# Two GpSimd jobs given to VectorE and ScalarE at the ends of the FP4 blocks, tiles finished ahead of the threshold, and a new order for the first expert slots

## The chip, the core and the metric

One core of a Trainium2 chip runs the whole program. Its engines work side by side and wait for each other through semaphores: TensorE (PE, matmuls; PEld is its weight load), VectorE (DVE), ScalarE (ACT), GpSimd (POOL) and SyncE (SP, which issues DMAs). The metric is device time in microseconds (us). The kernel before took 769.46 us (median of 3 runs, 768.16 to 769.58).

## The reference, cut to what matters

Two layers of a gated network over 2048 tokens (16 tiles of 128) of width 512, four residual additions in a row:

```
x = x + tanh(g_xattn[0]) * experts(layernorm(x), token ids, ctx)    # stage 1: four experts, each token uses one
x = x + tanh(g_ffn[0])   * rmsnorm(fp4_ffn(layernorm(x)))           # stage 2: gate, up, silu, down; FP4 weights
x = x + tanh(g_xattn[1]) * (fp8(layernorm(x)) @ fp8(ctx) + mask)    # stage 3
x = x + tanh(g_ffn[1])   * ternary_ffn(layernorm(x))                # stage 4: weights rounded to -1, 0, 1
fp8(v):      scale = 448 / max|v|;  clip(v * scale) rounded to fp8, / scale
ternary(w):  scale = mean|w| + eps; clip(round(w / scale), -1, 1)
```

What stages 3 and 4 need is prepared while stage 2 runs: the mean magnitude of each of the three ternary matrices and their rounding, the largest entry of the context and its rounding to FP8, and for each finished tile of stage 2 its mean, variance and largest distance from the mean.

## The kernel before, in words

Every engine has its own program, written out by hand in the order in which it runs; an instruction that waits holds all that stands behind it on its engine.

**Stage 1** sorts the tokens by expert into 19 slots of 128 (`stage1`, L115). GpSimd gathers the rows of a slot with an indirect DMA (`gather`, L305) and computes the first guess of the inverse deviation (`guess`, L319). VectorE takes the statistics (`statistics`, L574), normalises (`normalise`, L621) and splits off a low part (`low_part`, L597) after ScalarE has made the high one (`high_part`, L368). TensorE transposes both (`transpose_x`, L459), multiplies with the gate matrix (z, L480), and two steps later with the down matrix. Beside it FP4 words come in by SyncE's queue in 19 chunks (`load_words`, L257, which starts when the rows of slot 0 have come, L265), VectorE shifts and masks them (`shift_and_mask`, L603) and ScalarE turns them into weights (`words_to_weights`, L406). VectorE's list for the first slots stands at L650 to L658; from L659 on it is a loop over steps. In the step before slot 0's hidden layer the list reads: statistics of slot 2, low part of slot 1, shift and mask of chunk 0, normalisation of slot 2. `keep_busy` (L108) is a row of matmuls whose result nobody reads.

**Stage 2** (`stage2`, L710) runs four blocks of four tiles. In a block TensorE computes 11 gate and up products of 512 tokens in four quarters each (`pair`, L1116); ScalarE scales quarters 0 and 2 (`scale_gate`, `scale_up`, L1005, L1010), VectorE quarter 1 (`scale_both`, L1238), and GpSimd splits the hidden layer into two halves of 16 bits (`hidden`, L917). Then come the four down products, one for each tile (`down`, L1142; 33 matmuls a tile). Between them stand the transposes of the next block's tiles (L1107) and one small matmul that sums the lanes of a ternary matrix's magnitudes (L1193, it stands in the middle of the second tile's down product, and TensorE waits there for VectorE's `all_sums`, L1253). The accumulator of tile n+2 is that of tile n, so the third down product waits until VectorE has added the first tile to the residual (`finish`, L1339; semaphore x2_done).

At the end of a block VectorE has this list (L1432 to L1456): normalise two tiles of the next block, quantise one piece of context (from block 1 on), `all_sums`, `threshold` (L1257), round piece 0 of a ternary matrix (`round_piece`, L1285: `find_below` and `find_above`), then for each of three tiles the mean square (`mean_square`, L1335, which waits for ScalarE's `square`, L1038), `finish`, a normalisation, `reach` (L1355) and more rounding. `finish` waits in turn for GpSimd's power (`rms`, L926), and `reach` for GpSimd's centring of the finished tile (`centre`, L930). A piece of context takes four VectorE instructions (`context_exponent`, L1312, and `context_magic`, L1323) and a subtraction on GpSimd (`context`, L943). Which piece goes to which block is set by QUANTISED (L79): none in block 0, piece 0 and 1 at the ends of blocks 1 and 2, pieces 2 and 3 inside block 3, and 4 to 7 between the tiles at its end (L1414 to L1430). The scale of the context is made inside block 1 (`context_scale`, L1299) from a matmul at L1182. SyncE loads the pieces in the order of LOADS (L787) into five slots, each when the piece five places earlier has been read.

**Stages 3 and 4** follow, tile by tile (from L1459); the change does not touch them.

Of the kernel before, what the change touches and what calls it, by code (L numbers as in the profile page):

```python
# [22 lines left out]
P = 128  # L23
# [50 lines left out]
LIMITS = (4, 11, 14)  # L74
# [4 lines left out]
QUANTISED = (((), ()), ((), (0,)), ((), (1,)), ((2, 3), (4, 5, 6, 7)))  # L79
EXPONENT_AT = ((), (), (), (7, 9))  # L80
# [5 lines left out]
SPARE_1, SPARE_2, SPARE_MAX, SPARE_CONTEXT, SPARE_TILES, SPARE_LAST = 10, 18, 10, (8, 8), (8, 9), 6  # L86
# [28 lines left out]
def stage1(core, scope, x, tok, ctx_t, packed, scales, gu_scales, g_xattn, g_ffn, rows):  # L115
# [134 lines left out]
    def _(sp):  # L250
# [14 lines left out]
        sp.wait_ge(gathered[0], 16)  # L265
# [17 lines left out]
    def _(pool):  # L283
# [45 lines left out]
        gather(1)  # L329
        guess(0)  # L330
        gather(2)
# [104 lines left out]
    def _(pe):  # L436
# [32 lines left out]
        for i in STEPS:  # L469
# [3 lines left out]
            if (s := slot_of(i, 0)) is not None:  # L473
                z_expert = expert_of(s)
                if s == 0:
                    pe.wait_ge(c_lo_done, E)
# [25 lines left out]
    def _(dve):  # L502
# [149 lines left out]
        statistics(0)  # L652
        split_context(2)
        normalise(0)
# [3 lines left out]
        normalise(1)  # L658
        for i in STEPS[2:]:  # L659
# [9 lines left out]
            if (s := slot_of(i, 2)) is not None:  # L669
                low_part(s)  # L670
# [39 lines left out]
def stage2(core, scope, x, rows, staged):  # L710
# [43 lines left out]
    free_tiles = xt[:, BLOCKS % 2].rearrange("p a k t -> p (a k t)").bitcast(F32)  # L754
    context_buffers = [(scaled_magic[:, 0, :], scaled_magic[:, 1, :]), (free_tiles[:, 0:PIECE], free_tiles[:, PIECE:2 * PIECE])]
# [6 lines left out]
    ps_limit = ps_u[:, 1, 0:P]  # L762
# [27 lines left out]
    for b in range(BLOCKS):  # L790
# [5 lines left out]
        LOADS += [("quantise", CONTEXT, p) for p in QUANTISED[b][1]]  # L796
        if b < BLOCKS - 1:
            LOADS += [("round", b, p) for p in range(2)]
# [77 lines left out]
    def scaled_and_magic(p):  # L876

        return context_buffers[p % 2 if p in QUANTISED[BLOCKS - 1][0] + QUANTISED[BLOCKS - 1][1] else 0]

# [19 lines left out]
    def _(pool):  # L899
# [43 lines left out]
        def context(p):  # L943
            scaled, magic = scaled_and_magic(p)
            pool.wait_ge(quant, 3 * p + 3)
            pool.tensor_tensor(quantised(p), scaled, magic, ALU.subtract).then_inc(piece_quantised, 1)

# [11 lines left out]
        for b in range(BLOCKS):  # L959
# [4 lines left out]
            for f in range(F2):  # L964
# [5 lines left out]
                if f - 1 in EXPONENT_AT[b]:  # L970
                    context(QUANTISED[b][0][EXPONENT_AT[b].index(f - 1)])
# [3 lines left out]
            if last:  # L975
                context(QUANTISED[b][1][0])
            for t in range(BT - 1):
                rms(BT * b + t)
                if last:
                    context(QUANTISED[b][1][t + 1])  # L980
                centre(BT * b + t)
                if not last and t < 2:
                    low(b, t + 2)
                if not last:
                    for p in QUANTISED[b][1][t:t + 1]:
                        context(p)
# [4 lines left out]
    def _(act):  # L991
# [61 lines left out]
        for b in range(BLOCKS):  # L1053
# [11 lines left out]
            if last:  # L1065
                for t in range(BT):
                    square(b, t)
# [1038 lines left out]
```

## Time and profile before

| | us |
|---|---|
| median of 3 runs | 769.46 |
| the profiled execution | 769.39 |
| its span, first to last instruction | 767.6 |
| stage 1, about | 0 to 157 |
| stage 2, about | 168 to 518 |
| PE busy | 648.1 (84%) |
| DVE busy | 608.4 (79%) |
| ACT busy | 481.0 (63%) |
| POOL busy | 425.9 (55%) |

A row of the timeline reads: start (us from the span's start), duration, engine, line, operation, output <- inputs, shape, count; in brackets, how long the engine had been idle before it and which instruction ended that. The duration of a matmul of 512 columns is 0.38 us at the full granted clock and 0.63 us at half of it, and such matmuls start 0.22 or 0.43 us apart, as they overlap.

### The profile page before, as it was taken

How to read it: one execution, taken by the hardware profiler on the slowest of the kernel's cores; microseconds unless marked ns; L12 is line 12 of the kernel's file. 1: busy time of each engine (PE TensorE's matmuls, PEld its weight loads, DVE VectorE, ACT ScalarE, POOL GpSimd, SP SyncE). 2: the span in 40 equal slices, each digit the busy share in tenths (PEclk: the TensorE clock that was granted, in tenths of full speed). 3: DMA queues.
4: the chain of work that ended last, by engine and by line, in shares of the span. 5: the costliest groups of instructions: out<-in, count | busy, mean ns of one | idle time of the engine just before them, and what ended most of it. 6: DMA issues, size and time to landing. Idle time of an engine off the chain costs nothing. (4 is left out here: it accounts for less than half of the span.)

```text
span 767.6 us, 11576 instructions
## 1 busy us (share of the span) xinstructions
PE 648.1 (84%) x3397; PEld 299.9 (39%) x3443; DVE 608.4 (79%) x1054; ACT 481.0 (63%) x728; POOL 425.9 (55%) x513
## 2 busy tenths in 40 slices
PE   0599999837998799879997899656899999999997
PEld 0245555413334344433443344222344444444443
DVE  7688888626785779687778789984899999999874
ACT  5278877704975578456862485003587887878873
POOL 2556676413553356454655378553467778677640
PEclk9999999977999999999999999887999999999999
DMA  6655975138855411542034211001000000000001
GB/s 248 151 154 167 278 211 131 56 103 251 208 170 187 164 56 32 180 156 100 28 97 150 84 55 55 1 0 55 1 15 15 28 14 14 27 14 27 15 14 42
DMA packets 23654, 72.05 MB, mean 94 GB/s; under 512 B 3000, under 2 KB 4024, under 8 KB 22968
## 3 DMA queue, kind: packets, MB, share of 16 engines
q1 hardware_dynamic: 18712, 57.32, 23.9%
q0 software_dynamic: 4896, 14.16, 6.7%
q8 instruction: 24, 0.39, 0.2%
q14 instruction: 22, 0.18, 0.1%
HBM read 62.29 MB, written 9.18 MB: 93 GB/s over the span
## 5 line engine op out<-in xcount | busy, mean ns | idle before, releaser
L1113 PE MATMUL s_ps_gu<-s_xt,gu 128*128 128x512 f16 x352 | 137.6, 391 | 10.2 <-DVE s_ps_gu L1242 8.9
L1114 PE MATMUL s_ps_gu<-s_xt,gu 128*128 128x512 f16 x352 | 136.9, 389 | 0.0
L1154 PE MATMUL s_ps_gu<-down_hi,s_hh 128*128 128x512 bf16 x168 | 65.0, 387 | 16.1 <-DVE resid L1349 14.7
L1242 DVE TENSOR_TENSOR s_ps_gu<-s_ps_gu,gu_ratio 128x1024 f32<-128x1024 f32 x44 | 54.1, 1230 | 27.9 <-PE s_ps_gu L1114 27.8
L1007 ACT ACTIVATE s_ps_gu<-s_ps_gu,gu_ratio 128x512 f32<-128x512 f32 x88 | 58.1, 660 | 28.3 <-PE s_ps_gu L1114 28.2
L922 POOL CAST s_hh<-s_h 128x512 bf16<-128x512 f32 x44 | 39.8, 904 | 50.8 <-DVE s_h L1250 50.7
L1780 PE MATMUL s_ps_g<-tern,s_xqt 128*128 128x512 fp8e4 x256 | 66.5, 383 | 1.0 <-ACT s_xqt L1696 0.9
L1155 PE MATMUL s_ps_gu<-down_lo,s_hh 128*128 128x512 bf16 x173 | 66.9, 387 | 0.4
L1156 PE MATMUL s_ps_gu<-down_hi,s_hl 128*128 128x512 bf16 x172 | 66.6, 387 | 0.2
L1780 PE MATMUL s_ps_u<-tern,s_xqt 128*128 128x512 fp8e4 x256 | 66.5, 383 | 0.0
L1113 PEld LDWEIGHTS s_ps_gu<-s_xt,gu 128*128 128x128 bf16 x352 | 34.9, 99 | 75.5 <-ACT s_ps_gu L1012 16.4
L1825 PE MATMUL s_ps<-tern,s_hqt 128*128 128x512 fp8e4 x256 | 57.9, 379 | 0.7 <-issue 0.7
L1012 ACT ACTIVATE s_ps_gu<-s_ps_gu,gu_ratio 128x512 f32<-128x512 f32 x88 | 58.0, 659 | 0.3 <-PE s_ps_gu L1114 0.2
L924 POOL TENSOR_TENSOR s_hl<-s_h,s_hh 128x512 f16<-128x512 f32 x44 | 53.4, 1215 | 3.6
L1889 DVE SCALAR_TENSOR_TENSOR s_h<-s_ps_u,s_up_scale,s_sg 128x512 f32<-128x512 f32 x64 | 47.8, 748 | 7.2 <-PE s_ps_u L1780 2.5
L1114 PEld LDWEIGHTS s_ps_gu<-s_xt,gu 128*128 128x128 bf16 x352 | 35.2, 100 | 33.0 <-issue 3.3
L934 POOL TENSOR_SCALAR s_centred<-resid,x_mean_var 128x512 f32<-128x512 f32 x15 | 26.8, 1785 | 35.9 <-DVE x_mean_var L1353 35.9
L1657 ACT ACTIVATE s_sg<-s_ps_g,s_gate_scale 128x512 f32<-128x512 f32 x64 | 43.3, 677 | 3.9 <-PE s_ps_g L1780 2.8
L2017 DVE TENSOR_SCALAR s_hq<-s_h,s_h_abs 128x1024 f32<-128x1024 f32 x32 | 42.5, 1369 | 1.5
L1020 ACT ACTIVATE s_sg<-s_ps_gu,gu_ratio 128x512 f32<-128x512 f32 x44 | 30.2, 687 | 15.8 <-PE s_ps_gu L1114 15.3
L1250 DVE SCALAR_TENSOR_TENSOR s_h<-s_ps_gu,gu_ratio,s_sg 128x512 f32<-128x512 f32 x44 | 32.8, 746 | 8.9 <-ACT s_sg L1020 8.3
L1894 DVE TENSOR_REDUCE s_h_abs<-s_h 128x1 f32<-128x1024 f32 x32 | 38.9, 1215 | 0.6
(289 smaller groups left out, 1597.5 us busy)
## 6 DMA issues: line engine op xcount, KB each, us to landing
stage<-staged SPq DMA_DIRECT2D x52, 512.0 KB, 4.1
s_last_slot<-staged SPq DMA_DIRECT2D x12, 512.0 KB, 4.1
tern<-packed SPq DMA_DIRECT2D x11, 512.0 KB
stage<-ctx_t SPq DMA_DIRECT2D x4, 1024.0 KB, 10.0
out<-resid SPq DMA_DIRECT2D x16, 256.0 KB, 2.0
resid<-x SPq DMA_DIRECT2D x3, 1024.0 KB, 11.5
resid<-rows_after_experts POOLq DMA_DIRECT2D x3, 1024.0 KB, 13.8
tern<-packed SPq DMA_DIRECT2D x8, 352.0 KB
```

The source lines that it names most:

```text
L924: pool.tensor_tensor(hl[:, f, :], h[:, n % HRING, :], hh[:, f, :], ALU.subtract).then_inc(hl_done, 1)
L1007: act.activation(ps_g[:, f % BANKS, :], ps_g[:, f % BANKS, :], ACT.Copy, scale=core.gu_ratio[:, f, k:k + 1])\
L1012: act.activation(ps_u[:, f % BANKS, :], ps_u[:, f % BANKS, :], ACT.Copy, scale=core.gu_ratio[:, F2 + f, k:k + 1])\
L1113: pe.matmul(bank, core.gu[:, cols], x_hi, start=(k == 0), stop=False, skip_group_check=True)
L1114: return pe.matmul(bank, core.gu[:, cols], x_lo, start=False, stop=True, skip_group_check=True)
L1154: pe.matmul(ps_y[t % 2], h_hi, core.down_hi[:, cols], start=(f == 0), stop=False)
L1155: pe.matmul(ps_y[t % 2], h_hi, core.down_lo[:, cols], start=False, stop=False)
L1156: mm = pe.matmul(ps_y[t % 2], h_lo, core.down_hi[:, cols], start=False, stop=(f == F2 - 1))
L1242: dve.tensor_tensor(ps_gu[:, f % BANKS], ps_gu[:, f % BANKS], ratio, ALU.mult).then_inc(scaled_by_dve, 1)
L1780: mm = pe.matmul(bank[c % 2][:], xqt[:, k, :], core.tern[:, matrix, k * I4 + c * D:k * I4 + (c + 1) * D], start=(k == 0), stop=(k == KT - 1))
L1825: mm = pe.matmul(ps_4[:], hqt[:, i // 8, (i % 8) * P:(i % 8 + 1) * P], core.tern[:, 2, i * D:(i + 1) * D], start=(i == 0), stop=(i == I4 / ...
L1889: dve.scalar_tensor_tensor(h[:, c, :], ps_u[c % 2][:], up_scale[:], sg[:, c % 2, :], ALU.mult, ALU.mult).then_inc(h_done, 1)
```

## The change

In words, by the parts that the diff touches:

- **Stage 1.** Slot 2 is gathered before GpSimd's guess for slot 0; the FP4 words begin to load when slot 1's rows have come; VectorE normalises slot 0 ahead of the split of context 2 and makes the low part of slot 1 straight after its normalisation; five matmuls whose result nobody reads stand ahead of TensorE's wait for the last context split.
- **Stage 2, context.** The subtraction is VectorE's (`context_rounded`), with one pair of buffers. Piece 0 is quantised at the end of block 0, 1 and 2 at the ends of blocks 1 and 2, 3 and 4 inside block 3 (4 is finished behind it), 5 to 7 between its last tiles. The scale is made at the end of block 0, from a matmul behind the first tile's transposes.
- **Stage 2, centring.** ScalarE takes the absolute distance from the mean of the first three tiles of each block; the fourth stays with GpSimd (VectorE for the very last).
- **Stage 2, order.** At the end of blocks 0 to 2 VectorE finishes the first tile and normalises the third of the next block ahead of `all_sums` and `threshold`; `find_below` and `find_above` of pieces 1 and 3 stand on either side of `mean_square`.

```
-LIMITS = (4, 11, 14)
+LIMITS = (8, 11, 14)
-QUANTISED = (((), ()), ((), (0,)), ((), (1,)), ((2, 3), (4, 5, 6, 7)))
-EXPONENT_AT = ((), (), (), (7, 9))
+QUANTISED = (((), (0,)), ((), (1,)), ((), (2,)), ((3, 4), (5, 6, 7)))
+EXPONENT_AT = ((), (), (), (7, 10))
...
-        sp.wait_ge(gathered[0], 16)
+        sp.wait_ge(gathered[1], 16)
...
         gather(1)
+        gather(2)
         guess(0)
-        gather(2)
         gather(3)
...
                 if s == 0:
+                    keep_busy(pe, ps_y[0][:], core.ident_f16[:], ..., SPARE_Z)      # SPARE_Z = 5
                     pe.wait_ge(c_lo_done, E)
...
         statistics(0)
+        normalise(0)
         split_context(2)
-        normalise(0)
         low_part(0)
         statistics(1)
         split_context(3)
         normalise(1)
+        low_part(1)
...
-            if (s := slot_of(i, 2)) is not None:
+            if (s := slot_of(i, 2)) is not None and i > -1:
                 low_part(s)
... GpSimd: context(p) and its calls are gone, and centre of the first three tiles
... ScalarE, behind square(b, t) and evacuate or high, for t = 0, 1, 2:
+        def centre(n):
+            act.wait_ge(out_var_done, n + 1)
+            if n > 0:
+                act.wait_ge(reach_done, n)
+            act.activation(centred[:], core.resid[:, n, :], ACT.Abs, scale=-1.0, bias=core.x2_mean_var[:, n, 0:1])
...
+            centre(BT * b)            # behind high(b, 2)
+            centre(BT * b + 1)        # behind high(b, 3)
             evacuate(b, 3)
+            centre(BT * b + 2)
             if b < BLOCKS - 2:
                 sum_part(b + 1, 3)
... TensorE
                 transposes(b, 0)
+                if b == 0:
+                    pe.wait_ge(diag_done, 1)
+                    pe.matmul(ps_lanes, core.ones[:], diag[:], start=True, stop=True).then_inc(limit_mm, 1)
... VectorE
+        def context_rounded(p):
+            dve.wait_ge(quant, 3 * p + 3)
+            dve.tensor_tensor(quantised(p), scaled, magic, ALU.subtract).then_inc(piece_quantised, 1)
... VectorE, the end of block 3
+                open_piece, *pieces = QUANTISED[b][0][-1:] + QUANTISED[b][1]
+                context_magic(open_piece)
+                context_rounded(open_piece)
+                context_exponent(pieces[0])
+                context_magic(pieces[0])
                 for t in range(BT - 1):
                     mean_square(BT * b + t)
+                    context_rounded(pieces[t])
                     finish(BT * b + t)
+                    if t + 1 < len(pieces):
+                        context_exponent(pieces[t + 1])
+                        context_magic(pieces[t + 1])
                     reach(BT * b + t)
... VectorE, the end of blocks 0 to 2, as it reads now
             normalise(b, 0)
             normalise(b, 1)
             if b == 0:
                 largest_of_lanes()
             else:
                 context_exponent(QUANTISED[b][1][0])
             mean_square(BT * b)
             if b > 0:
                 context_magic(QUANTISED[b][1][0])
             finish(BT * b)
             normalise(b, 2)
             if b == 0:
                 context_scale()
             else:
                 context_rounded(QUANTISED[b][1][0])
             all_sums(b)
             threshold(b)
             round_piece(b, 0)
             reach(BT * b)
             if b == 0:
                 context_exponent(...); context_magic(...); context_rounded(...)
             find_below(b, 1)
             mean_square(BT * b + 1)
             find_above(b, 1)
             finish(BT * b + 1)
             normalise(b, 3)
             round_piece(b, 2)
             reach(BT * b + 1)
             find_below(b, 3)
             mean_square(BT * b + 2)
             find_above(b, 3)
             finish(BT * b + 2)
             round_piece(b, 4)
             reach(BT * b + 2)
```

## Rows read from the trace of the kernel before

**Rows 1.** Timeline of all engines at the start of stage 1 (columns as above).
```profile
14.99 1.75 POOL L309 DMA_INDIRECT resid<-x,gather_i  x1 [0.30 <-issue]
...
21.98 1.02 POOL L309 DMA_INDIRECT resid<-x,gather_i  x1 [0.18 <-issue]
...
32.87 0.69 DVE L578 BATCH_NORM_STATS2 stats<-resid 128x6 f32<-128x512 f32 x1 [3.15 <-DMA resid<-x,gather_i]
...
35.80 1.06 ACT L411 ACTIVATE gu<-tern 128x1024 bf16<-128x1024 f16 x1 [5.41 <-DVE tern L611]
...
38.39 0.60 PE L454 MATMUL ps_z<-c_hi,xt 128*128 x1 [3.34 <-ACT xt L384]
```
**Rows 2.** Timeline at the end of block 0: TensorE, VectorE, ScalarE, GpSimd.
```profile
240.25 0.16 DVE L1255 TENSOR_REDUCE s_single<-s_part_abs 128x1 f32<-128x8 f32 x1 [5.11 <-ACT s_junk L1036]
...
240.55 0.30 PE L1193 MATMUL s_ps_gu<-s_single,ones 128*128 128x1 f32 x2
...
240.81 0.19 ACT L1044 ACTIVATION_READ_ACCUMULATOR s_junk<-s_ps_gu 128x1 f32 x1
...
241.41 0.75 DVE L1275 TENSOR_SCALAR s_below<-stage,s_w_half 128x1024 bf16<-128x1024 f32 x1
...
243.46 0.15 DVE L1337 TENSOR_SCALAR s_single<-s_single 128x1 f32<-128x1 f32 x1
...
244.28 0.22 DVE L1343 SCALAR_TENSOR_TENSOR s_single<-s_single 128x1 f32<-128x1 f32 x1 [0.67 <-POOL s_single L928]
...
244.98 0.75 DVE L1349 SCALAR_TENSOR_TENSOR resid<-s_ps_gu,s_single,resid 128x512 f32<-128x512 f32 x1
...
246.59 0.73 DVE L1224 TENSOR_SCALAR s_sg<-resid,s_mean_var,s_rs 128x512 f32<-128x512 f32 x1
...
248.67 0.69 DVE L1357 TENSOR_REDUCE x_reach<-s_centred 128x1 f32<-128x512 f32 x1 [1.35 <-POOL s_centred L934]
...
258.93 0.40 PE L1107 MATMUL s_ps_t<-ident_f,s_xh 128*128 128x128 f16 x4 [2.19 <-POOL s_xl L915]
...
269.60 0.39 PE L1113 MATMUL s_ps_gu<-s_xt,gu 128*128 128x512 f16 x1 [2.92 <-DVE s_ps_gu L1242]
```
**Rows 3.** Groups by line: a scaled ScalarE pass, a 512-wide VectorE subtraction.
```profile
L1671 ACT ACTIVATE s_u<-resid,s_x_shift,s_x_scale 128x512 f32 (+1 forms) x16 | 12.9, 807 | 14.0 <-DVE s_x_shift L1874 14.0
...
L1917 DVE TENSOR_TENSOR s_q<-s_u,s_magic 128x512 bf16<-128x512 f32 x3 | 2.1, 692 | 0.1
```
**Rows 4.** Timeline inside block 1 (context scale) and at its end.
```profile
290.16 0.26 DVE L1304 TENSOR_REDUCE c_max<-s_ps_t 128x1 f32<-128x128 f32 x1
...
318.11 0.69 DVE L1321 TENSOR_SCALAR s_scaled_magic<-s_scaled_magic 128x1024 int32<-128x1024 int32 x1
...
319.56 1.22 DVE L1329 SCALAR_TENSOR_TENSOR s_scaled_magic<-s_scaled_magic 128x1024 f32<-128x1024 f32 x1
...
321.55 0.20 ACT L1044 ACTIVATION_READ_ACCUMULATOR s_junk<-s_ps_gu 128x1 f32 x1
...
352.17 0.39 PE L1113 MATMUL s_ps_gu<-s_xt,gu 128*128 128x512 f16 x1 [1.23 <-DVE s_ps_gu L1242]
```
**Rows 5.** Timeline of the end of block 3: VectorE, GpSimd and TensorE.
```profile
474.42 0.75 DVE L1250 SCALAR_TENSOR_TENSOR s_h<-s_ps_gu,gu_ratio,s_sg 128x512 f32<-128x512 f32 x1
...
489.20 2.34 POOL L946 TENSOR_TENSOR stage<-s_xt 128x1024 bf16<-128x1024 f32 x1 [0.94 <-DVE s_xt L1329]
...
489.47 2.08 DVE L1347 SCALAR_TENSOR_TENSOR s_single<-s_single,gates 128x1 f32<-128x1 f32 x1
...
492.39 0.61 PE L1154 MATMUL s_ps_gu<-down_hi,s_hh 128*128 128x512 bf16 x1 [5.97 <-DVE resid L1349]
...
513.68 0.14 DVE L1337 TENSOR_SCALAR s_single<-s_single 128x1 f32<-128x1 f32 x1
```
**Rows 6.** Stretches: length, busy PE, PEld, DVE, ACT, POOL, then granted clock, DMA, GB/s.
```profile
270.70:274.10 3.40, 3.40 (x10) 1.20 (x8) 3.06 (x6) 1.47 (x3) 1.32 (x1) 0.50 0.57 233
...
489.10:495.90 6.80, 3.51 (x9) 1.32 (x10) 6.09 (x10) 0.00 (x0) 4.48 (x2) 0.50 0.00 0
```

More of the change, by code:

```diff
@@ L329, in _ @@
         gather(1)
+        gather(2)
         guess(0)
-        gather(2)
         gather(3)
@@ L652, in _ @@
         statistics(0)
+        normalise(0)
         split_context(2)
-        normalise(0)
         low_part(0)
@@ L668, in _ @@
                 low_hidden(s)
-            if (s := slot_of(i, 2)) is not None:
+            if (s := slot_of(i, 2)) is not None and i > -1:
                 low_part(s)
@@ L991, in _, with centre @@
     def _(act):
+        def centre(n):
+            act.wait_ge(out_var_done, n + 1)
+            if n > 0:
+                act.wait_ge(reach_done, n)
+            act.activation(centred[:], core.resid[:, n, :], ACT.Abs, scale=-1.0, bias=core.x2_mean_var[:, n, 0:1])\
+                .then_inc(centred_done, 1)
         def high(b, t):
@@ L1065, in _ @@
             if last:
-                for t in range(BT):
+                for t in range(BT - 1):
                     square(b, t)
+                    centre(BT * b + t)
+                square(b, BT - 1)
                 continue
@@ L1179, in _ @@
                     down(b, 0, 2, 4)
-                if b == 1 and (f, k) == (2, 3):
-                    pe.wait_ge(diag_done, 1)
-                    pe.matmul(ps_t[:, 0, 0].rearrange("p k t -> p (k t)").bitcast(F32)[:, 0:P], core.ones[:], diag[:],
-                              start=True, stop=True).then_inc(limit_mm, 1)
             down(b, 0, 4, F2)
@@ L1190, in _ @@
                 transposes(b, 0)
+                if b == 0:
+                    pe.wait_ge(diag_done, 1)
+                    pe.matmul(ps_lanes, core.ones[:], diag[:], start=True, stop=True).then_inc(limit_mm, 1)
                 down(b, 1, 0, LIMIT_AT)
@@ L1329, in context_magic, with context_rounded @@
             dve.scalar_tensor_tensor(scaled, scaled, -FP8_MAX, magic, ALU.max, ALU.add).then_inc(quant, 1)
-        def context(p):
-            context_exponent(p)
-            context_magic(p)
+        def context_rounded(p):
+            dve.wait_ge(quant, 3 * p + 3)
+            dve.tensor_tensor(quantised(p), scaled, magic, ALU.subtract).then_inc(piece_quantised, 1)
         def mean_square(n):
@@ L1433, in _ @@
             normalise(b, 1)
-            for p in QUANTISED[b][1]:
-                context(p)
             if b == 0:
                 largest_of_lanes()
+            else:
+                context_exponent(QUANTISED[b][1][0])
+            mean_square(BT * b)
+            if b > 0:
+                context_magic(QUANTISED[b][1][0])
+            finish(BT * b)
+            normalise(b, 2)
+            if b == 0:
+                context_scale()
+            else:
+                context_rounded(QUANTISED[b][1][0])
             all_sums(b)
@@ L1450, in _ @@
             reach(BT * b + 1)
-            round_piece(b, 3)
+            find_below(b, 3)
             mean_square(BT * b + 2)
+            find_above(b, 3)
             finish(BT * b + 2)
+            round_piece(b, 4)
             reach(BT * b + 2)
-            for p in range(4, ROUNDS_BELOW[b]):
-                round_piece(b, p)
 def stages34(core, scope, bias, out):
```

84 lines of the change are left out of this document (37 added, 47 removed).

## The prediction, written before the change was run

> **What bounds the kernel now.** The page's shares come first: PE is busy 84% of the span, DVE 79%, so no single engine is full and the time sits in particular places. The timeline of TensorE, read for its idle times, shows them. Inside the blocks of stage 2 and in stages 3 and 4 its waits are short; the long ones stand at the start of stage 1, at the end of each FP4 block and at the end of stage 2. Then the timelines of the engines that end those waits say why.
>
> At the start of stage 1 VectorE stands 3.15 us for the rows of slot 2, whose gather GpSimd issued only at 21.98, behind its guess for slot 0. Behind that statistics instruction stand the low part of slot 1 and the masking of chunk 0; ScalarE waits 5.41 us for the latter, and TensorE comes to slot 1's product at 38.39 [rows 1]. At a block's end TensorE waits for `finish`, for transposes that need a GpSimd subtraction (2.19 us) queued behind the centring, and last for `scale_both`, which VectorE reaches late because its list is long (2.92 us after block 0, ending at 269.60) [rows 2]. VectorE itself stands 1.35 us for a centring there and 0.67 us for a power. At the end of block 3 TensorE stands 5.97 us for the first `finish`: VectorE is quantising context, and beside GpSimd's subtraction of 2.34 us an operation on one column lasts 2.08 us, which takes 0.22 us elsewhere [rows 2, 5].
>
> All times below are on the trace's own scale; each part gives how far its last event moves.
>
> **Stage 1.** GpSimd ends its second gather at 14.99 + 1.75 = 16.74 [rows 1]. The third now follows at 17.0 instead of 21.98, so its rows land some 5 us earlier and the 3.15 us go. VectorE, free at 29.7 when that wait began, then runs low part 1 to 31.1 (ScalarE's high part comes 0.7 after the normalisation), statistics 2 to 31.9, and shift and mask 0 to 33.3, where the mask ended at 35.8: ScalarE's 35.80 becomes 33.3, and all that hangs on it moves 2.3 to 2.5 us. Slot 1's product starts 2.5 us earlier. What could be late next: the FP4 words start to load one gather later, but chunk 0 is wanted only at 32 and no mask waits for its words. Moving slot 0's normalisation exchanges one idle time for another, 0. The five idle matmuls fill TensorE's wait for the last split and cost nothing while that lasts. I take **-2.5** (bounds -3.2 and 0, if later slots give it back).
>
> **The price of an operation that moves.** The trace has no such subtraction of 1024 columns on VectorE. The 512-wide one takes 0.69 us and another 1024-wide operation with two inputs in SBUF 1.22 [rows 3, 4]; I take 1.2, bounds 0.69 and 2.5 (double, if GpSimd is in its way). Centring on ScalarE is nearest to a pass with per-lane scale and bias, 0.81 us [rows 3]; I take 0.75, bounds 0.6 and 1.0. Quantising a piece on VectorE is 1.45 (exponent: 0.75 as for a `find_below`, and 0.69), 1.95 (magic: 0.69 and 1.22) and 1.2 [rows 2, 4]. `finish` from its first operation to the next normalisation is 244.28 to 246.6, 2.4 with the gap, the addition being done after 1.45; the mean square and the power ahead of it are 0.85 unless something runs meanwhile; sum, lane matmul and threshold are 240.25 to 241.41, 1.15; a whole rounding 2.05, of which `find_below` 0.8 and `find_above` 1.25; normalise 0.7, reach 0.65 [rows 2]. The context scale is 0.9, from 290.16 on [rows 4].
>
> **End of block 0.** ScalarE's square of the first tile still ends at 241.0, behind its sums [rows 2]. From there VectorE: mean square and power 0.85, finish 2.4, normalise 0.7, context scale 0.9, at 245.85 `all_sums`. TensorE has been at the lane matmul since 240.55: **it stands 5.5 us in the middle of the second tile, where it did not stand before**. VectorE goes on: threshold 1.15, rounding 2.05, reach 0.65, piece 0 of the context 4.6, below 0.8, mean square 0.1, above 1.25 (it hides the power), finish 2.4, normalise 0.7, rounding 2.05, reach 0.65, below, mean square and above 2.15, finish 2.4: together 25.7 from 241.0, so the third tile's variance is there at 266.7. Now **ScalarE's centring of this tile stands ahead of its next sum and of block 1's first gate scaling**: 0.75 + 1.24 + 0.65, 269.35. TensorE then does two quarters and six down matmuls, 14 x 0.216 = 3.0, to 272.4, where the product stood that began at 269.60. That is **+2.8** (bounds 0 and +4.5). It carries a whole piece more than before. TensorE alone would be earlier: after 246.2 it has 93 matmuls and some transposes, 21.4 us at full clock, 267.6. After its waits before, the first matmuls start 0.43 instead of 0.22 apart (the one at 492.39 lasts 0.61 us) and the granted clock is half, 1.2 of 2.4 GHz; one such stretch, from 270.7 to 274.1, follows the 2.92 us wait now [rows 5, 6]. It costs block 1 about 1 us, estimated from 8 matmuls at 0.21 us each less what other waits would take anyway; whether a stretch like it comes again is open, so I count half, **-0.5**.
>
> **End of blocks 1 and 2.** The first square ends at 321.75 [rows 4]; VectorE has done the exponent meanwhile. Magic 1.95 and mean square 0.1 (hiding the power), finish 2.4, normalise 0.7, subtraction 1.2: `all_sums` at 328.1, 7 us after TensorE has come to it. The second tile's square can end at 328.3 + 15 matmuls + 0.8, 332.3, or 333.9 if 1.5 us go to the low clock after so long a wait (3.5 us of it at half pace followed the 5.97 us one) [rows 6]; VectorE, at its `find_below` by 332.75, waits 1.1. Then 11.6 us of the same list without context: the variance of the third tile at 345.5; ScalarE 2.65, TensorE 3.0: 351.2, where 352.17 stood: **-0.9**. In block 2, whose waits in the trace are those of block 1 81.4 us later, ScalarE has no sums for a next matrix, and TensorE's own 328.3 + 21.4 + 1.5 = 351.2 is the later one: **-0.9** again, and the low clock behind the 2.92 us wait after it is gone, **-0.7**. So the long hold pays itself back: what it delays is TensorE, which at a block's end has been waiting for VectorE anyway. Bounds for the two together -5 and +5.
>
> **End of block 3.** The last hidden product ends at 475.15 as before [rows 5]. VectorE: exponent and magic of piece 4, 4.0 beside GpSimd's last split (3.4 without it), subtraction 1.2, exponent and magic 5, 3.45, mean square, subtraction 1.2, 0.7 to the addition and 0.75 in it: done at 486.6. TensorE needs it at 486.4: **the 5.97 us become 0.3**. On from there: rest of finish 0.95, exponent and magic 6 3.45, reach 0.65, mean square 0.1, subtraction 1.2, finish 2.4: 495.3 (third product wants the addition at 493.8, and gets it at 494.4). Piece 7 the same without more context behind it: 503.1. ScalarE centres to 504.0 and squares the last tile to 504.8, and the last mean square stands at 504.85 where it stood at 513.68 [rows 5]: **-8.8** (bounds -10 and -4). Everything behind it is unchanged.
>
> One rule of the Trainium skill speaks against this part: "SBUF — State Buffer", section "Who interferes with whom", says that a VectorE instruction with two inputs in SBUF and a GpSimd instruction that reads SBUF exclude each other, the later one waiting for the whole of the other. Rows 5 agree (2.08 us beside GpSimd's 2.34). By it the new subtraction may hold GpSimd's split of the last hidden layers 1.2 us; as VectorE is the later of the two there, the result would be 758.7 at most.
>
> **Sum.** -2.5 + 2.8 - 0.5 - 0.9 - 0.9 - 0.7 - 8.8 = -11.5 on a profiled execution of 769.39 (span 767.6 and 1.8 around it), 0.1 under the median of 769.46: **758.0 us**.
>
> **Rivals.** (1) Stage 1 gives nothing, since a later slot waits for words or rows instead: 760.5. For it: landings of gathers are slow once words load. Against: no mask waits for words. (2) The end of block 3 gives half, as ScalarE's centring now holds `square` and GpSimd's split is slowed: 762.4. For it: square and centring alternate on one queue; against: ScalarE is nearly idle there. (3) The ends of the blocks come out better, since VectorE works without GpSimd beside it: 1.7 us each, 753. (4) Slower: the hold in front of the lane matmul becomes the bound. TensorE stands 5.5, 7 and 7 us in the middle of its work; if the half clock lasts for 30 matmuls after it (+6.3 us), block 0 ends at 246.2 + 27.7 = 273.9 and block 1 at 356.0, 4.3, 3.8 and 3.8 us behind before, 11.9 in sum, against 11.3 gained elsewhere: 770. It decides from about 28 matmuls on; 35 make 773. For it: such a hold exists nowhere before. Against: after the 5.97 us wait the half clock lasts 3.5 us, 8 or 9 matmuls [rows 6]. (5) The change does not do what it says, as when the third gather lands no sooner or the freed GpSimd is waited for elsewhere: 767 to 770.
>
> **Chances.** Forecast 0.55 (755 to 761), (1) 0.12, (2) 0.14, (3) 0.10, (4) 0.05, (5) 0.04. About 0.2%, 1.5 us, can be told from no change: faster 0.92, same 0.03, slower 0.05. The range for 8 in 10 is 752.5 to 764.
>
> **What would show it.** Slot 1's product near 36 (the 3.15 us wait gone); a wait of 5.5 to 7.5 us ahead of the lane matmul (L1193 before) at three block ends; no centring as a releaser of VectorE; the first gate scaling of a block behind ScalarE's centring; the wait of 5.97 us near zero and no one-column operation of 2 us. It would be wrong if blocks 1 and 2 start more than 2 us later within stage 2, or if new waits appear inside them.

## The result and the profile after

| | before | after |
|---|---|---|
| median of 4 runs, us | 769.12 (768.16 to 769.58) | 760.60 (759.57 to 763.00) |
| profiled execution, its span | 769.39, 767.6 | 760.37, 758.6 |

The ratio is 0.9895 (95% interval 0.987 to 0.9921): 8.5 us less, where 11.5 were forecast. The first `scale_both` of each block, which VectorE does in every version, and the `s_diag` operation at the start of stage 3 cut the span into pieces. Their starts in the two traces, and my terms for the same pieces:

| landmark | before | after | moved | in this piece | forecast for the piece |
|---|---|---|---|---|---|
| first `scale_both` of block 0 | 187.55 | 185.24 | -2.31 | -2.31 | -2.5 |
| of block 1 | 268.31 | 268.30 | -0.01 | +2.30 | +2.8 |
| of block 2 | 350.88 | 349.31 | -1.57 | -1.56 | -0.5 - 0.9 |
| of block 3 | 432.27 | 430.34 | -1.93 | -0.36 | -0.9 |
| `s_diag` | 520.84 | 511.04 | -9.80 | -7.87 | -0.7 - 8.8 |
| end | 767.6 | 758.6 | -9.0 | +0.80 | 0 |

The page of after, its busy times first:

```profile
PE 646.4 (85%) x3402; PEld 299.7 (40%) x3448; DVE 599.1 (79%) x1062; ACT 488.7 (64%) x740; POOL 387.5 (51%) x493
```

GpSimd lost 38 us of work and ScalarE won 8. VectorE, which took the subtractions (9.7 us), is busy 9 us less all the same: its one-column operations of 2 us are gone (5.6 us), and its passes on context and its rounding take 12.6 us less (an exponent pass beside GpSimd's subtraction lasted 2.72 us before, and 0.69 elsewhere).

**Stage 1**, timeline of after: GpSimd's gathers, ScalarE, TensorE (answers [rows 1]).

```profile
14.98 1.75 POOL L309 DMA_INDIRECT resid<-x,gather_i  x1 [0.30 <-issue]
17.04 1.89 POOL L309 DMA_INDIRECT resid<-x,gather_i  x1 [0.30 <-issue]
...
32.84 1.06 ACT L411 ACTIVATE gu<-tern 128x1024 bf16<-128x1024 f16 x1 [3.01 <-DVE tern L612]
...
27.20 0.39 PE L454 MATMUL ps_z<-c_hi,xt 128*128 x1 [0.95 <-DVE c_lo L571]
...
35.43 0.60 PE L454 MATMUL ps_z<-c_hi,xt 128*128 x1 [4.13 <-ACT xt L384]
```

The third gather starts at 17.04, VectorE has no wait for slot 2's rows any more, ScalarE's 35.80 is 32.84 and slot 1's product starts at 35.43 instead of 38.39. But the wait ahead of that product grew from 3.34 to 4.13 us, and its matmuls run at half clock (0.60 against 0.39 at 27.20).

**End of block 0**, timeline of after: VectorE, ScalarE, TensorE (answers [rows 2]).

```profile
239.22 0.15 DVE L1329 TENSOR_SCALAR s_single<-s_single 128x1 f32<-128x1 f32 x1 [5.89 <-ACT s_junk L1035]
...
243.67 0.15 DVE L1250 TENSOR_REDUCE s_single<-s_part_abs 128x1 f32<-128x8 f32 x1
...
264.44 0.18 DVE L1345 BATCH_NORM_AGGREGATE x_mean_var<-s_out_stats 128x2 f32<-128x6 f32 x1
...
268.30 1.23 DVE L1237 TENSOR_TENSOR s_ps_gu<-s_ps_gu,gu_ratio 128x1024 f32<-128x1024 f32 x1 [1.02 <-PE s_ps_gu L1110]
...
264.65 0.72 ACT L980 ACTIVATE s_centred<-resid,x_mean_var 128x512 f32<-128x512 f32 x1 [1.29 <-DVE x_mean_var L1345]
265.28 1.04 ACT L1027 ACTIVATE s_junk<-stage 128x1024 bf16<-128x1024 f32 x1
266.32 0.64 ACT L998 ACTIVATE s_ps_gu<-s_ps_gu,gu_ratio 128x512 f32<-128x512 f32 x1
...
243.87 0.58 PE L1188 MATMUL s_ps_gu<-s_single,ones 128*128 128x1 f32 x2 [4.70 <-DVE s_single L1250]
263.42 0.39 PE L1109 MATMUL s_ps_gu<-s_xt,gu 128*128 128x512 f16 x1 [0.43 <-ACT s_xt L993]
267.01 0.39 PE L1109 MATMUL s_ps_gu<-s_xt,gu 128*128 128x512 f16 x1 [1.27 <-ACT s_ps_gu L998]
```

TensorE stands 4.70 us at the lane matmul, as `all_sums` (L1250) comes behind the first `finish`. From the mean square at 239.22 to the third tile's variance at 264.44 VectorE has one wait, for the power, and one for the lane sum. Then come centring, sum and gate scaling on ScalarE, one behind the other, and TensorE waits 1.27 us for the last.

**End of block 1**, timeline of after (answers [rows 4]; block 2 is alike, with a hold of 6.91 us and waits of 1.95 and 0.45):

```profile
333.55 0.15 DVE L1329 TENSOR_SCALAR s_single<-s_single 128x1 f32<-128x1 f32 x1 [1.46 <-ACT s_junk L1035]
333.62 1.28 DVE L1277 SCALAR_TENSOR_TENSOR tern<-stage,s_w_half,s_below 128x1024 fp8e4<-128x1024 f32 x1
335.36 0.22 DVE L1335 SCALAR_TENSOR_TENSOR s_single<-s_single 128x1 f32<-128x1 f32 x1 [0.45 <-POOL s_single L927]
...
333.78 1.54 POOL L927 TENSOR_TENSOR s_single<-s_single,neg_half 128x1 f32<-128x1 f32 x1 [5.33 <-DVE s_single L1329]
...
327.55 0.59 PE L1188 MATMUL s_ps_gu<-s_single,ones 128*128 128x1 f32 x2 [6.93 <-DVE s_single L1250]
```

The hold is 6.93 us. Behind it VectorE waits 1.46 us for the second tile's square, which hangs on that hold, and 0.45 us for a power of 1.54 us.

**End of block 3**, timeline of after (answers [rows 5]):

```profile
482.35 0.15 DVE L1329 TENSOR_SCALAR s_single<-s_single 128x1 f32<-128x1 f32 x1
482.47 1.22 DVE L1325 TENSOR_TENSOR stage<-s_scaled_magic 128x1024 bf16<-128x1024 f32 x1
484.13 0.22 DVE L1335 SCALAR_TENSOR_TENSOR s_single<-s_single 128x1 f32<-128x1 f32 x1 [0.43 <-POOL s_single L927]
...
503.94 0.14 DVE L1329 TENSOR_SCALAR s_single<-s_single 128x1 f32<-128x1 f32 x1
...
482.58 1.51 POOL L927 TENSOR_TENSOR s_single<-s_single,neg_half 128x1 f32<-128x1 f32 x1 [6.82 <-DVE s_single L1329]
...
485.64 0.39 PE L1150 MATMUL s_ps_gu<-down_hi,s_hh 128*128 128x512 bf16 x1 [1.87 <-DVE resid L1341]
```

TensorE's 5.97 us are 1.87, and 0.72 more for the second tile's `finish`; the subtraction takes 1.22 us, and the last mean square stands at 503.94 instead of 513.68. New is a power of 1.51 us, beside the subtraction, for which VectorE waits 0.43 us; three tiles have it alike. The last tile's power, with nothing beside it, lasts 0.54.

**The clock**, stretches of after in which the granted clock was half (columns: busy us of each engine with instructions, then PEclk):

```profile
33.70:40.60 6.90, 5.17 (x13) 1.93 (x14) 5.81 (x13) 3.77 (x6) 3.81 (x4) 0.51 0.60 202
242.00:248.80 6.80, 4.93 (x13) 2.06 (x14) 5.71 (x16) 2.28 (x4) 1.16 (x1) 0.51 0.18 42
323.90:330.70 6.80, 3.15 (x9) 1.46 (x10) 5.78 (x12) 2.34 (x4) 1.32 (x1) 0.51 0.31 117
```

Both stretches of [rows 6] are gone, the one behind the start of block 1 and the one behind the 5.97 us wait, as is the one that before had at 434.5 in block 3; each of the three holds has one of 6.8 us now, and slot 1's product keeps one of about that length.

### The profile page after: what moved, and what is told of

Read it like the earlier page. It is cut to its first block and busy times, and to the rows that moved or that the text cites. A ratio compares the mean times of both kernels' runs of the same rounds, so it can differ in the third digit from the quotient of the medians.

```text
span 758.6 us, 11586 instructions
## 1 busy us (share of the span) xinstructions
PE 646.4 (85%) x3402; PEld 299.7 (40%) x3448; DVE 599.1 (79%) x1062; ACT 488.7 (64%) x740; POOL 387.5 (51%) x493
## 5 line engine op out<-in xcount | busy, mean ns | idle before, releaser
L1109 PE MATMUL s_ps_gu<-s_xt,gu 128*128 128x512 f16 x352 | 135.7, 386 | 6.1 <-DVE s_ps_gu L1237 3.0
L1110 PE MATMUL s_ps_gu<-s_xt,gu 128*128 128x512 f16 x352 | 135.2, 384 | 0.0
L927 POOL TENSOR_TENSOR s_single<-s_single,neg_half 128x1 f32<-128x1 f32 x16 | 14.3, 892 | 84.6 <-DVE s_single L1329 84.6
```

Source lines behind the costliest of these rows:

```text
L1109: pe.matmul(bank, core.gu[:, cols], x_hi, start=(k == 0), stop=False, skip_group_check=True)
L1110: return pe.matmul(bank, core.gu[:, cols], x_lo, start=False, stop=True, skip_group_check=True)
```

## Experiments

Theory: VectorE's list is what bounds a block's end, the hold costs only the VectorE waits that hang on it, and VectorE work that reads two buffers is what stretches GpSimd's power. Rivals: the hold itself is the bound; the gains come from edits other than I said. Every time is a median, beside runs of the kernel before on the same chip; the ratio is to those.

### Is the hold the bound? early_sums

```
     else: context_exponent(...)
+    if b > 0: all_sums(b)
     mean_square(BT * b)
     if b > 0: context_magic(...)
+    else: context_scale(); all_sums(b)
     finish(BT * b); normalise(b, 2)
-    if b == 0: context_scale()
-    else: context_rounded(...)
-    all_sums(b)
+    if b > 0: context_rounded(...)
     threshold(b)
```

> The changed kernel with all_sums ahead of the first tile's finish (in block 0 behind the context's scale, both now beside GpSimd's power; in blocks 1 and 2 ahead of the mean square). TensorE then has no wait of 4.7, 6.9 and 6.9 us at the lane matmul. Theory, VectorE's list is what bounds a block's end and the hold was mostly paid back: gone are only VectorE's own idle times that hang on the hold, 0.67 + 0.68 us in block 0, 0.68 + 1.46 + 0.45 in block 1, 0.68 + 1.95 + 0.45 in block 2, 7.0 in all at most, less 1 to 2 us for half clock that may come back behind the block starts: 753.6 to 755.6. Rival, the hold is the bound and costs its whole length: 760.6 - 18.5 = 742. Second rival, TensorE's other waits (for finish of the tile two places back) take up all of it: 759 to 760.6.

753.40 us against 768.95, ratio 0.9799 (0.9785 to 0.9812): 7.2 us under the changed kernel, 0.2 below the theory's range and far from 742. TensorE in the trace of early_sums, blocks 0 and 1:

```profile
239.30 0.38 PE L1188 MATMUL s_ps_gu<-s_single,ones 128*128 128x1 f32 x2 [1.09 <-DVE s_single L1250]
254.15 0.39 PE L1150 MATMUL s_ps_gu<-down_hi,s_hh 128*128 128x512 bf16 x1 [3.19 <-DVE resid L1341]
...
319.15 0.38 PE L1188 MATMUL s_ps_gu<-s_single,ones 128*128 128x1 f32 x2 [0.21 <-DVE s_single L1250]
332.77 0.39 PE L1150 MATMUL s_ps_gu<-down_hi,s_hh 128*128 128x512 bf16 x1 [1.86 <-DVE resid L1341]
```

The holds of 4.70 and 6.93 us are 1.09 and 0.21; instead TensorE waits 3.19 and 1.86 us later, for VectorE's `finish`. Between the landmarks blocks 0, 1 and 2 take 82.21, 78.61 and 77.81 us, where after has 83.06, 81.01 and 81.03: 0.85, 2.40 and 3.22 less, close to the 1.35, 2.6 and 3.1 of VectorE waits that the theory named. So 18.5 us of holding cost 7. The half clock behind the block starts, which could have taken a part back, did not return in blocks 1 and 2. In block 0 the context scale moved ahead of `finish` together with `all_sums`.

### Is VectorE's list alone the bound? no_piece_0 and no_hold_no_piece_0

```
 context piece 0, at the end of block 0:
-    four passes over 1024 columns, then tensor_tensor(quantised(0), scaled, magic, subtract)
+    the four passes over 1 column, then tensor_copy(quantised(0), below[:, 0, :])
```

> The changed kernel with the quantising of context piece 0 left out: its four passes at the end of block 0 are one column wide, and a copy of a flag buffer fills its place, so that VectorE's list there is about 3.3 us shorter (4.6 against 0.8 + 0.5). Theory, VectorE's list is the bound at the end of block 0 and TensorE stands close behind it: after its hold TensorE waits only 0.43 and 1.27 us, so 1.3 to 1.7 us come out, 759. Rival A, VectorE's list alone is the bound: 3.3 us, 757.3. Rival B, the hold and TensorE's pace behind it are the bound: 0, 760.6.

> early_sums with the quantising of context piece 0 left out as in no_piece_0, so that neither the hold nor the piece is there. Theory, with TensorE's hold gone VectorE's list alone is the bound at the end of block 0, and TensorE has 3.19 + 0.43 + 1.27 us to give: the whole 3.3 us of the shorter list come out, 753.4 - 3.3 = 750.1, against the 1.7 us that came out where the hold was. Rival, TensorE or ScalarE is as late as VectorE there also without the hold: 751.7 or more.

With the hold: 758.93 against 768.79 (0.9868, 0.9854 to 0.9882), 1.7 us under the changed kernel. Without it: 749.95 against 768.37 (0.9761, 0.9747 to 0.9774), 3.45 under early_sums. Measured against the kernel before on the same chip, these gains are 1.3 and 2.9 us; in the traces block 0 is 2.08 and 3.89 us shorter. VectorE in the trace of no_piece_0 shows where the other half went:

```profile
250.46 0.15 DVE L1335 TENSOR_SCALAR s_single<-s_single 128x1 f32<-128x1 f32 x1 [1.06 <-ACT s_junk L1035]
...
252.28 0.22 DVE L1341 SCALAR_TENSOR_TENSOR s_single<-s_single 128x1 f32<-128x1 f32 x1 [0.45 <-POOL s_single L927]
```

Its list is 3.5 us shorter, and it now waits 1.06 us for the square of a tile that TensorE finished late, behind its hold and at half clock, and 0.45 for a power: 1.5 of the 3.5 us go into waits. Without the hold neither wait is there, and the shorter list comes out nearly whole.

### What stretches GpSimd's power? power_beside_reach

```
 for t in range(BT - 1):
     mean_square(BT * b + t)
+    if t > 0: reach(BT * b + t - 1)
     context_rounded(pieces[t]); finish(BT * b + t)
     ...
-    reach(BT * b + t)
 mean_square(NT - 1)
+reach(NT - 2)
 finish(NT - 1)
```

> The changed kernel with reach of the tile before put between mean square and the context subtraction at the end of block 3, so that GpSimd's power of one column runs beside a VectorE instruction with one SBUF input instead of one with two. Theory, two-input VectorE work is what stretches the power from 0.55 to 1.5 us: the power of tiles 13 and 14 falls to about 0.55, VectorE's waits of 0.44 us ahead of their finish go, and the last tile's 0.66 us wait is covered; the first operation of the last finish stands at 503.8 instead of 504.74, time 759.7. Rival, any VectorE work stretches it: power 1.2 us or more beside reach, the last finish moves less than 0.3 us, time 760.6.

Tiles 12 and 13 in its trace, VectorE and GpSimd:

```profile
482.92 0.15 DVE L1329 TENSOR_SCALAR s_single<-s_single 128x1 f32<-128x1 f32 x1
483.04 1.23 DVE L1325 TENSOR_TENSOR stage<-s_scaled_magic 128x1024 bf16<-128x1024 f32 x1
...
490.40 0.15 DVE L1329 TENSOR_SCALAR s_single<-s_single 128x1 f32<-128x1 f32 x1
490.46 0.68 DVE L1349 TENSOR_REDUCE x_reach<-s_centred 128x1 f32<-128x512 f32 x1
...
483.14 1.51 POOL L927 TENSOR_TENSOR s_single<-s_single,neg_half 128x1 f32<-128x1 f32 x1 [6.82 <-DVE s_single L1329]
490.63 0.54 POOL L927 TENSOR_TENSOR s_single<-s_single,neg_half 128x1 f32<-128x1 f32 x1 [5.97 <-DVE s_single L1329]
```

The same power lasts 1.51 us beside the subtraction, which reads two buffers, and 0.54 beside `reach`, which reads one. So the rival, that any VectorE work stretches it, falls. The time is 759.31 against 768.95 (0.9877, 0.9862 to 0.9892), 1.3 us under the changed kernel, with 0.9 expected; the interval doesn't tell it from the changed kernel, the row does.

The Trainium skill, "SBUF — State Buffer", section "Who interferes with whom", has this as a rule: a VectorE instruction with two inputs in SBUF and a GpSimd instruction that reads SBUF shut each other out for the whole of the one that came first, and a reduction with one input on VectorE never takes part. Both rows agree with it.

The number of inputs is not the whole of it, as other powers show. VectorE and GpSimd at the end of block 2 in the trace of early_sums:

```profile
398.37 0.68 DVE L1319 TENSOR_SCALAR s_scaled_magic<-s_scaled_magic 128x1024 f32<-128x1024 f32 x1
398.53 0.92 POOL L927 TENSOR_TENSOR s_single<-s_single,neg_half 128x1 f32<-128x1 f32 x1 [4.48 <-DVE s_single L1329]
...
408.62 1.30 DVE L1277 SCALAR_TENSOR_TENSOR tern<-stage,s_w_half,s_below 128x1024 fp8e4<-128x1024 f32 x1
408.66 0.55 POOL L927 TENSOR_TENSOR s_single<-s_single,neg_half 128x1 f32<-128x1 f32 x1 [3.34 <-DVE s_single L1329]
```

The pass at 398.37 has one input, and the power beside it lasts 0.92 us. The rounding (L1277) reads two buffers: the power that starts 0.04 us behind it lasts 0.55, while the one that starts 0.16 us behind it lasts 1.54 (333.62 and 333.78 in after, end of block 1 above). Each stretched power in these rows ends about 0.4 us after the VectorE instruction that had begun ahead of it. So the rows agree with an exclusion in which a VectorE start 0.04 us ahead is not enough and one 0.10 us ahead is (483.04 and 483.14 above), and in which some one-input passes take part too.

### What is the subtraction's engine worth? subtract_on_gpsimd

```
 GpSimd, behind the last hidden layer and behind each rms of block 3:
+    pool.wait_ge(quant, 3 * p + 3)
+    pool.tensor_tensor(quantised(p), scaled, magic, ALU.subtract)
 VectorE, the same four places:
-    context_rounded(p)
```

> The changed kernel with the context subtraction given back to GpSimd at the end of block 3 alone (pieces 4 to 7, one pair of buffers). Theory, GpSimd's subtraction of about 2.3 us and VectorE's work on the same data stand in each other's way: finish's one-column operation lasts about 2 us again, a tile's round is some 0.9 us longer (0.67 + 2.08 against 1.22 + 0.43 ahead of coef), and piece 5 waits 1.1 us for piece 4: 3.8 us in all, 764.4. Rival, the subtraction beside VectorE is free help: 1.2 to 1.6 us less for each of four pieces, 755.

765.46 against 768.79 (0.9953, 0.994 to 0.9966): 4.9 us over the changed kernel, the theory's side and a little more. Its trace:

```profile
485.76 2.28 DVE L1344 SCALAR_TENSOR_TENSOR s_single<-s_single 128x1 f32<-128x1 f32 x1 [0.65 <-POOL s_single L927]
...
485.69 2.34 POOL L944 TENSOR_TENSOR stage<-s_scaled_magic 128x1024 bf16<-128x1024 f32 x1
```

GpSimd begins at 485.69 and ends at 488.03; VectorE's one-column operation with two inputs begins 0.07 us later and ends at 488.04. It is the exclusion of the section before, seen from the other side.

### What is the centring's engine worth? centre_on_gpsimd

```
 GpSimd:   rms(BT * b + t)
+          centre(BT * b + t)
 ScalarE:
-          centre(BT * b + t)    (three places)
```

> The changed kernel with the centring of the first three tiles of each block given back to GpSimd. Theory, in the new order reach has so much other work ahead of it that the centring's engine hardly matters: ScalarE's 0.72 us ahead of the next block's first scaling goes, GpSimd's 1.6 us are waited for 0.5 to 1 us at the third tile and 0.8 at the end of block 3: 760 to 761.5. Rival, the centring on GpSimd costs what it cost before, a wait of 1.35 us for each block end or more since the first transposes now wait behind it: 763 to 765.

760.57 against 768.79 (0.9892, 0.9877 to 0.9906), the time of the changed kernel. Third tile of block 0, GpSimd and VectorE:

```profile
265.16 2.02 POOL L933 TENSOR_SCALAR s_centred<-resid,x_mean_var 128x512 f32<-128x512 f32 x1 [3.10 <-DVE x_mean_var L1335]
...
265.84 1.52 DVE L1267 SCALAR_TENSOR_TENSOR tern<-s_last_slot,s_w_half,s_below 128x1024 fp8e4<-128x1024 f32 x1
267.29 0.67 DVE L1339 TENSOR_REDUCE x_reach<-s_centred 128x1 f32<-128x512 f32 x1
267.89 1.22 DVE L1227 TENSOR_TENSOR s_ps_gu<-s_ps_gu,gu_ratio 128x1024 f32<-128x1024 f32 x1
```

`reach` comes without a wait even so, since a whole rounding stands ahead of it now. In this trace blocks 0 and 1 are 0.33 and 0.87 us shorter than in after, block 2 is 0.74 longer and block 3 to `s_diag` 1.96 longer, where nothing covers GpSimd's slower centring; the times say only that the sum is nothing. In the new order, the engine of the centring is worth nothing measurable.

### ScalarE's path into the next block: sum_behind_gate

```
 end of block:   centre(BT * b + 2)
-                if b < BLOCKS - 2: sum_part(b + 1, 3)
 next block, behind its first scale_gate and scale_up:
+                if 0 < b < BLOCKS - 1 and (f, k) == (0, 0): sum_part(b, 3)
```

> The changed kernel with ScalarE's fourth early sum of blocks 1 and 2 moved behind the block's first gate and up scaling. Theory, at the ends of blocks 0 and 1 the path is variance of the third tile, centring 0.72, sum 1.04, gate scaling, TensorE: the gate scaling comes 1.0 us earlier (265.3 instead of 266.32, 346.3 instead of 347.33), scale_both of both blocks about 1.0 earlier, 760.6 - 2 = 758.6. Rival, VectorE's list (free at 267.2 and 348.2) or TensorE is as late: 760 to 760.6. Second rival, the sum in its new place holds the next scalings up: 761 or more.

759.55 against 768.95 (0.988, 0.9864 to 0.9896): about 1 us, half of what the theory said, and by the times alone not told from 0. The gate scaling follows the third variance of block 0 in 0.8 us instead of 1.9, and VectorE then goes from `reach` to `scale_both` without its 1.02 us of waiting: there VectorE's list is the bound again, so the rival holds for the second half. At the end of block 1 VectorE still waits 0.61 us for TensorE.

### What did stage 1 gain? stage1_only, gathers_only, gathers_and_list

```
 gathers_only, on the kernel before:
-        sp.wait_ge(gathered[0], 16)
+        sp.wait_ge(gathered[1], 16)
...
         gather(1)
-        guess(0)
         gather(2)
+        guess(0)
 gathers_and_list: also VectorE's list in the new order (normalise(0) earlier, low_part(1) behind normalise(1))
 stage1_only: also the five spare matmuls (SPARE_Z) ahead of slot 0's product
```

> The kernel before with the edits of stage 1 alone (order of the gathers, start of the words, VectorE's first list, five spare matmuls). Theory: the third gather alone makes stage 1 shorter and nothing behind it takes that back, so the whole kernel gains what the landmarks at the end of stage 1 moved, 2.2 us: 769.1 - 2.2 = 766.9, and slot 1's product stands near 35.5 instead of 38.39. Rival: stage 2 hides it (its loads, or the first FP4 block's words), 768.5 to 769.1. Second rival: the stage-1 edits lengthen a stretch at half clock, under 1 us gained.

> The kernel before with the third gather ahead of the guess for slot 0 and the FP4 words started behind slot 1's rows, and VectorE's list and TensorE's matmuls as they were. Theory, the 3.15 us that VectorE stood for slot 2's rows are the whole of stage 1's gain, since in either order statistics 2 and low part 1 stand ahead of the mask of chunk 0: as stage1_only, 766.6. Rival, the new order of VectorE's list and the spare matmuls carry half of it: 767.7 or more.

> stage1_only without the five spare matmuls ahead of slot 0's product: the kernel before with the gathers and VectorE's list in the new order. gathers_only was 2 us faster than stage1_only; in the traces TensorE's half clock covers slot 0's product in gathers_only (26.2 to 33.8) and slot 1's in stage1_only (34.2 to 41.8), after a wait of 4.14 us. Theory, the spare matmuls hold the clock up where nothing waits for TensorE, and it then falls where slot 1's product is waited for: without them half clock stands at slot 0 and the time is that of gathers_only, 764.3. Rival, VectorE's new order (low part 1 early, so that TensorE's last transposes end early and its wait grows to 4.14 us) is the cause: 766.5.

| | us | before | ratio (95%) | less |
|---|---|---|---|---|
| gathers_only | 764.22 | 768.37 | 0.9951 (0.9937 to 0.9965) | 4.15 |
| gathers_and_list | 765.18 | 768.46 | 0.9952 (0.9938 to 0.9965) | 3.3 |
| stage1_only | 766.58 | 768.95 | 0.9968 (0.9956 to 0.998) | 2.4 |

Neither theory nor rival of gathers_only had this: the gathers gain 4.15 us, and the rest of stage 1's edits gives some of it back. The intervals of gathers_only and stage1_only just overlap; three_together and three_and_gathers below differ in the same way. TensorE at the first two products, in the trace of gathers_only and then of stage1_only:

```profile
27.74 0.60 PE L454 MATMUL ps_z<-c_hi,xt 128*128 x1 [2.46 <-DVE c_lo L570]
...
35.18 0.39 PE L454 MATMUL ps_z<-c_hi,xt 128*128 x1 [1.42 <-ACT xt L384]
```

```profile
27.21 0.39 PE L454 MATMUL ps_z<-c_hi,xt 128*128 x1 [0.95 <-DVE c_lo L571]
...
35.45 0.61 PE L454 MATMUL ps_z<-c_hi,xt 128*128 x1 [4.14 <-ACT xt L384]
```

The kernel before, whose slot 1 product stands in [rows 1] with 0.60, has slot 0's like this:

```profile
27.75 0.61 PE L454 MATMUL ps_z<-c_hi,xt 128*128 x1 [2.05 <-DVE c_lo L570]
```

Slot 1's product starts at nearly the same time in the first two, since it waits for ScalarE. In the kernel before both products run at half pace. In gathers_only only slot 0's does, where nobody waits for it, and TensorE then waits 1.42 us. So the gathers gain more than the 3.15 us that VectorE had waited: slot 1's product starts 3.2 us earlier than in the kernel before and runs at full clock as well, and slot 2's starts at 40.12 instead of 44.60. In stage1_only the spare matmuls keep slot 0's at full, TensorE is done early, waits 4.14 us, and slot 1's product runs at half clock (34.6 to 41.5); behind that one all of stage 1 queues. The last transposes of stage 1 stand at 146.94 in gathers_only and 149.11 in stage1_only. In gathers_and_list the half clock falls on slot 0 and, for 3.4 us more, on slot 1: 148.25. In these three traces the order is that of the half clock at slot 1 (none, 3.4 and 6.8 us). But its length is not fixed by the program: ten traces here have the stage 1 of the changed kernel and its wait of 4.13 or 4.14 us, and behind it six show 6.8 us of half clock and four show 3.4. Their last transposes stand at 148.03 to 149.11, so the rest of stage 1's edits costs 1 to 2 us. Which of the two edits does it, the spare matmuls or the list, these runs don't separate: gathers_and_list lies inside that range.

### Together: three_together and three_and_gathers

three_together is early_sums, power_beside_reach and sum_behind_gate on the changed kernel; three_and_gathers has also stage 1 as in gathers_only.

> The three edits early_sums, power_beside_reach and sum_behind_gate together on the changed kernel. Theory, they act at separate places (VectorE's list ahead of and behind the hold, the end of block 3, ScalarE's path into blocks 1 and 2): 753.4 - 1.3 - 1.05 = 751 us. Rival, with the hold gone VectorE's list is the bound at a block's start too and the earlier gate scaling gives nothing: 752.

> three_together with stage 1 as in gathers_only (VectorE's list as in the kernel before, no spare matmuls, the gathers and the words in the new order). Theory, the 2 us by which gathers_only beats stage1_only come on top, as stage 1 stands ahead of all the rest: 750.0 - 2.1 = 747.9. Rival, gathers_only's lead is a matter of where the half clock happened to fall, and another program behind it changes that: 749.5 to 750.5.

three_together: 749.97 against 768.79, 0.9754 (0.9742 to 0.9767), 1 us better than what its parts had let me expect. three_and_gathers: 747.71 (747.11 to 748.84) against 768.46, 0.9727 (0.9714 to 0.9741), as its theory said: 20.75 us under the kernel before and about 12 under the changed one. It computes all that the changed kernel does. Its first products are those of gathers_only (35.19 at full clock) and its last transposes of stage 1 stand at 146.94 too.

## Why the prediction was right or wrong

**The direction, and most of the terms.** The change is faster, by the mechanisms named: the gather's wait went, the hold appeared, and the 2 us one-column operations beside GpSimd's subtraction at the end of block 3 went. The operation prices held: subtraction 1.21 to 1.22 us (1.2 taken), centring 0.72 (0.75), a whole piece 4.6 (247.66 to 252.30). In the traces the sum was 2.5 us too good (-11.5 against -9.0): 1.6 of them in block 3 and at its end, 0.8 behind it, and smaller misses elsewhere that nearly cancel.

**Stage 1, size right, composition wrong.** Forecast -2.5, measured -2.31 in the trace and 2.4 in stage1_only. But the gathers were worth 4.15, as they also put slot 1's product at full clock, which the sum had not counted. The steps that failed are "The five idle matmuls ... cost nothing" and the 0 for VectorE's order: together they cost 1 to 2 us. That the two errors nearly cancel is luck. I had looked for what hides the spare matmuls and not for what they or the new order do to the clock of the product that is waited for.

**End of block 0, right.** Forecast a hold of 5.5 us, 25.7 us of list and +2.8; measured 4.70, 25.2 (239.22 to 264.44) and +2.30. One of the prediction's own signs of being wrong, block 1 starting more than 2 us later within stage 2, contradicts this term: it came, as the sum had it. The path behind it was as described: ScalarE's centring, sum and gate scaling, then TensorE. That VectorE alone sets this end was too strong: with piece 0 left out TensorE is the later one after 1.7 us.

**Blocks 1 and 2, right in sign.** -1.56 against -1.4 for block 1, -0.36 against -0.9 for block 2. The statement "the long hold pays itself back" is only half of it: against the kernel before it is true, and so rival 4 fell, but 7 of its 18.5 us stand in the changed kernel's time as VectorE waits, of which I had counted one (1.1 us; 1.46 measured, and 0.45 more for the power).

**End of block 3, the term that was too large.** Forecast -8.8 and -0.7 for the clock, measured -7.87 from the first `scale_both` of block 3 to `s_diag`. Two sizes were off: the power was counted as hidden in the subtraction, and it lasts 1.45 to 1.51 us there, so that VectorE waits 0.43 to 0.44 at each of three tiles, 1.3 in all; and the open piece's exponent and magic take 4.6 instead of 4.0, one pass on one input lasting 1.53 us beside GpSimd's split. The rule of the Trainium skill that I had weighed ("SBUF — State Buffer", "Who interferes with whom") was the right one at the wrong place: the split lasted 1.48 us and was over at 475.77, before VectorE's subtraction began, and it was GpSimd's power that was shut out, three times. Together these are 1.9 us, while the end of block 3, from the last hidden product to the last mean square, fell short by about 1.2; the rest of the sum was a little too dear. The 5.97 us became 1.87, not 0.3. The clock's -0.7 hardly shows: its half-clock stretch at 434.5 is gone, but from the first `scale_both` to the last hidden product block 3 takes 41.99 us instead of 42.15.

**Behind it.** "Everything behind it is unchanged" was off by 0.8: of the 9.80 us at `s_diag` 9.0 are left at the end. The half clock ends 7.5 us behind `s_diag` now instead of 5.8, and the first product of stage 3 already stands 0.7 us later behind `s_diag` than before. But other traces, with no edit behind `s_diag`, take 246.7 to 248.4 us from there to the end (before 246.76, after 247.56), so the 0.8 can't be called a cost of the change.

**The rivals.** (1) and (2) gave 760.5 and 762.4, near the measured time, but not by what happened: stage 1 did give its 2.3 and the end of block 3 gave nearly nine tenths of its 8.8. (3) fell: GpSimd still stands in VectorE's way at the blocks' ends. (4) was wrong about the bound, and right that the hold costs. (5) fell.

## What to carry over

A short operation that another engine waits for belongs at the front of a list even where the list is the bound: `all_sums` takes 0.15 us, and its place was worth 7. Beside GpSimd's small operations put a VectorE reduction, not a pass that reads two buffers; a one-input pass can stretch them too (0.92 us instead of 0.54). And before a spare matmul fills an idle time or a list is reordered, look where the low clock goes instead, and which product is waited for there.

## What the runs showed of the hardware that I had not expected

- A one-column power on GpSimd lasts 0.54 us alone or beside a reduction. Started 0.1 us or more behind a VectorE pass of 1024 columns it lasts 1.45 to 1.54 (two inputs, 1.2 to 1.3 us) or 0.92 (one input, 0.68 us); started 0.03 or 0.04 us behind a two-input one it keeps its 0.54 to 0.56. A one-column VectorE instruction lasts 2.28 us beside a GpSimd subtraction of 2.34.
- The half clock isn't only more or less; it moves. Where slot 0's product ran at full clock and ended sooner, the half clock fell on slot 1's, and the whole was 1 to 2 us slower.
- It also sets how finely one trace can be read. Block 1 takes 81.01 us in after and 82.30 in power_beside_reach, which changes nothing in block 1; the latter has half clock for 10.2 us there instead of 6.8. Differences of a block under about 1.3 us between two traces say nothing by themselves, and the -0.36 of block 2 above is one of them, as are the 0.85 us of early_sums in block 0 and the differences of blocks 0 to 2 in centre_on_gpsimd.
